# Projection operands of the differential attention held as fp32r pairs instead of f16 pairs

## The edit

Seven SBUF tensors of the differential attention change their type from f16 to fp32r: both parts of the projection weights, both parts of the transposed x, the two-part rows of the projection bias and of the output bias, and the rows of ones that multiply them. The remainders are now what fp32r rounding leaves. The matmuls themselves, their order, shapes and number stay.

```diff
--- before.py
+++ after.py
@@ -1479,8 +1479,8 @@
         nm = Names(nc, ctx, tag)
         qkv_bias, wo_bias, head_w, lam_in = later.qkv_bias, later.wo_bias, later.head_w, later.lam_in
         rope_cos, rope_sin = later.rope_cos, later.rope_sin
-        wqkv_hi = nm.sb("wqkv_hi", [P, QKV], F16)
-        wqkv_lo = nm.sb("wqkv_lo", [P, QKV], F16)
+        wqkv_hi = nm.sb("wqkv_hi", [P, QKV], F32R)
+        wqkv_lo = nm.sb("wqkv_lo", [P, QKV], F32R)
         wo = nm.sb("wo", [P, P], F32)
         ident_bf = nm.sb("ident_bf", [P, P], BF16)
         ident_h = nm.sb("ident_h", [P, P], F16)
@@ -1494,11 +1494,11 @@
         var = nm.sb("var", [P, 2], F32)
         rstd = nm.sb("rstd", [P, 2], F32)
         xn = nm.sb("xn", [P, 2, P], F32)
-        xT_hi = nm.sb("xT_hi", [P, S], F16)
-        xT_lo = nm.sb("xT_lo", [P, S], F16)
-        bias_rows = nm.sb("bias_rows", [2 * LO, QKV], F16)
-        two_ones = nm.sb("two_ones", [2 * LO, P], F16)
-        wo_rows = nm.sb("wo_rows", [2 * LO, P], F16)
+        xT_hi = nm.sb("xT_hi", [P, S], F32R)
+        xT_lo = nm.sb("xT_lo", [P, S], F32R)
+        bias_rows = nm.sb("bias_rows", [2 * LO, QKV], F32R)
+        wo_rows = nm.sb("wo_rows", [2 * LO, P], F32R)
+        two_ones = nm.sb("two_ones", [2 * LO, P], F32R)
         v_new = nm.sb("v_new", [P, 2, HEADS, HD], F32)
         v = nm.sb("v", [P, 2, 2, HEADS, PACK], F32)
         by_cos = nm.sb("by_cos", [P, 2, 2 * MAPS, HD], F32)
@@ -1883,14 +1883,14 @@
             statistics(0)
             dve.wait_ge(later.diff_in, later.DIFF_LOADS)
             once(nc.vector.tensor_copy(wqkv_hi[:], later.wqkv[:]))
-            nc.vector.tensor_tensor(wqkv_lo[:], later.wqkv[:], wqkv_hi[:], ALU.subtract)
+            nc.vector.tensor_tensor(wqkv_lo[:], later.wqkv[:], wqkv_hi[:].bitcast(F32), ALU.subtract)
 
             def prepare_bias():
-                once(nc.vector.memset(two_ones[:], 0.0))
-                for row in (0, LO):
-                    nc.vector.memset(two_ones[row:row + 1], 1.0)
+                once(nc.vector.memset(two_ones[:].bitcast(F32), 0.0))
+                nc.vector.memset(two_ones[0:1].bitcast(F32), 1.0)
+                nc.vector.memset(two_ones[LO:LO + 1].bitcast(F32), 1.0)
                 once(nc.vector.tensor_copy(bias_rows[:], qkv_bias[0:2 * LO]))
-                nc.vector.tensor_tensor(bias_rows[LO:2 * LO], qkv_bias[LO:2 * LO], bias_rows[LO:2 * LO],
+                nc.vector.tensor_tensor(bias_rows[LO:2 * LO], qkv_bias[LO:2 * LO], bias_rows[LO:2 * LO].bitcast(F32),
                                         ALU.subtract).then_inc(prepared, 1)
 
             def prepare_packs():
@@ -1905,7 +1905,7 @@
                 nc.vector.tensor_copy(mask[:], later.causal[:].unsqueeze(1).broadcast_to([P, 4, P]))
                 nc.vector.tensor_scalar(wo[:], later.diff_wo[:], head_w[:, 0:1], 1.0 - LAMBDA_INIT, ALU.mult, ALU.mult)
                 once(nc.vector.tensor_copy(wo_rows[:], wo_bias[0:2 * LO]))
-                nc.vector.tensor_tensor(wo_rows[LO:2 * LO], wo_bias[LO:2 * LO], wo_rows[LO:2 * LO], ALU.subtract)
+                nc.vector.tensor_tensor(wo_rows[LO:2 * LO], wo_bias[LO:2 * LO], wo_rows[LO:2 * LO].bitcast(F32), ALU.subtract)
                 if routed:
                     nc.vector.memset(going[:, :, 1:], 1.0)
                     nc.vector.memset(going[:, :, 0], 0.0)
@@ -2150,7 +2150,7 @@
                                 prepare_bias()
                         if u == 3:
                             dve.wait_ge(xT_hi_ready, A + 1)
-                            nc.vector.tensor_tensor(xT_lo[:], m_ps[:, 0, 0:S], xT_hi[:],
+                            nc.vector.tensor_tensor(xT_lo[:], m_ps[:, 0, 0:S], xT_hi[:].bitcast(F32),
                                                     ALU.subtract).then_inc(xT_ready, 1)
                             if below(A, 1):
                                 prepare_packs()
```

## The program it belongs to

```python
x = x + _L0_attn_ref(_layernorm(x), ...)

def _L0_attn_ref(x, Wq, bq, Wk, bk, Wv, bv, Wo, bo, ...):   # 16 heads, hd = 8
    q = (x @ Wq.T + bq)          # 256 columns
    k = (x @ Wk.T + bk)          # 256 columns
    v = (x @ Wv.T + bv)          # 128 columns
    ...
    q1, q2, k1, k2 = (_apply_rope(t, cos, sin) for t in (q1, q2, k1, k2))
    s1 = q1 @ k1.T * scale; s2 = q2 @ k2.T * scale
    a1 = softmax(where(causal, neg, s1)); a2 = softmax(where(causal, neg, s2))
    out = (a1 - lam * a2) @ v
    out = out * rsqrt(mean(out * out) + EPS) * head_norm_w * (1.0 - LAMBDA_INIT)
    return out @ Wo.T + bo
```

## Baseline

| | before |
|---|---|
| median of 3 runs | 1322.5 us (1322.21 to 1324.04) |
| profiled execution, its own time | 1324.04 us |
| its span | 1322.3 us, granted TensorE clock 0.921 |
| TensorE matmul busy | 1092.7 us (83%) |
| TensorE weight loads busy | 819.8 us (62%) |
| VectorE busy | 985.9 us (75%) |
| GpSimd busy | 856.6 us (65%) |
| ScalarE busy | 724.3 us (55%) |

### Its profile

One profiled execution on the slowest core, in us unless ns is written; L12 is line 12 of the kernel. 1 busy time (PEld: TensorE's weight loads), 2 busy tenths in 40 slices (PEclk: granted clock), 3 DMA queues, 4 the chain that ended last, 5 costly groups with the idle time before them and its releaser, 6 DMA issues. The chain is left out here.

```text
span 1322.3 us, 32967 instructions
## 1 busy us (share of the span) xinstructions
PE 1092.7 (83%) x11805; PEld 819.8 (62%) x11805; DVE 985.9 (75%) x2554; ACT 724.3 (55%) x1311; POOL 856.6 (65%) x1033
## 2 busy tenths in 40 slices
PE   2753996389999999999999988579994988999697
PEld 1432775156666666666666665368883875777577
DVE  6872885588888888989898875378885936888672
ACT  4721554446667676667666676335662744444174
POOL 4874777225667688878787887544774315889651
PEclk9886998589999999999999999679997898999989
DMA  8113431011110011111011010143323100000001
GB/s 258 45 48 106 112 106 53 26 39 26 26 25 20 20 30 34 33 30 33 25 34 34 24 28 12 43 132 93 105 74 115 36 1 0 1 1 1 0 25 40
DMA packets 63980, 62.78 MB, mean 47 GB/s; under 512 B 11088, under 2 KB 53488, under 8 KB 63440
## 3 DMA queue, kind: packets, MB, share of 16 engines
q1 hardware_dynamic: 54384, 39.66, 11.4%
q0 software_dynamic: 9440, 21.02, 4.7%
HBM read 28.10 MB, written 24.17 MB: 40 GB/s over the span
## 5 line engine op out<-in xcount | busy, mean ns | idle before, releaser
L1784 ACT ACTIVATE diff_prob<-diff_st_ps 128x512 f32<-128x512 f32 x384 | 227.8, 601 | 160.9 <-PE diff_st_ps L2227 154.2
L1933 DVE TENSOR_REDUCE diff_q_pack<-diff_s_ps 128x2 f16<-128x512 f32 (+1 forms) x384 | 262.1, 692 | 63.5 <-PE diff_s_ps L2210 60.9
L1719 POOL TENSOR_SCALAR_AFFINE_SELECT diff_prob<-diff_prob 128x256 f32<-128x256 f32 (+1 forms) x384 | 188.0, 497 | 121.9 <-ACT diff_prob L1784 119.6
L431 POOL DMA_INDIRECT exp_ys<-moe_y_sb,moe_dest x156 | 152.7, 979 | 86.8 <-ACT moe_y_sb L514 54.1
L2210 PE MATMUL diff_s_ps<-diff_k_one,diff_qT 128*128 128x128 f16 (+1 forms) x1024 | 149.8, 249 | 0.0
L2227 PE MATMUL diff_st_ps<-diff_qmT,diff_k_one 128*128 128x256 f16 (+1 forms) x1024 | 147.7, 248 | 0.3 <-ACT diff_prob L1784 0.2
L2250 PE MATMUL diff_ot_ps<-diff_prob,diff_v 128*32 128x128 f32 x3072 | 125.5, 282 | 9.1 <-POOL diff_prob L1719 6.8
L507 ACT ACTIVATE moe_h_hi<-moe_h 128x512 f16<-128x512 f32 x94 | 59.2, 630 | 88.2 <-DVE moe_h L737 88.2
L1686 POOL TENSOR_TENSOR diff_rms<-diff_ms,all_neghalf 128x8 f32<-128x8 f32 x64 | 105.0, 1641 | 3.7 <-DVE diff_ms L1957 2.8
L2210 PEld LDWEIGHTS diff_s_ps<-diff_k_one,diff_qT 128*128 128x128 f16 x1024 | 90.7, 99 | 22.2 <-issue 0.7
L2250 PEld LDWEIGHTS diff_ot_ps<-diff_prob,diff_v 128*32 128x32 f32 x3072 | 73.3, 110 | 44.5 <-issue 23.3
(11 more groups left out here) (390 smaller groups left out, 3069.8 us busy)
## 6 DMA issues: line engine op xcount, KB each, us to landing
moe_xg<-exp_xs SPq DMA_DIRECT2D x78, 130.0 KB, 2.3
diff_k_one<-diff_kT SPq DMA_DIRECT2D x128, 64.0 KB, 2.0
diff_yg<-exp_ys SPq DMA_DIRECT2D x14, 256.0 KB, 3.0
fetched_yg<-exp_ys SPq DMA_DIRECT2D x7, 512.0 KB, 3.9
exp_ys<-moe_y_sb,moe_dest POOLq DMA_INDIRECT x156
all_x<-in_x SPq DMA_DIRECT2D x4, 512.0 KB, 5.1
moe_up<-in_w SPq DMA_DIRECT2D x16, 128.0 KB, 3.9
out<-all_x SPq DMA_DIRECT2D x8, 256.0 KB, 2.3
```

The source lines that it names most:

```text
L431: nc.gpsimd.indirect_dma_start(out=ew.ys, out_offset=bass.IndirectOffsetOnAxis(ap=dest[:, s, j:j + 1], axis=0), in_=y_sb[:, s % YR, j], in ...
L1719: nc.gpsimd.affine_select(out=pr, in_=pr, compare_op=ALU.is_ge, fill=0.0, base=0, pattern=[[0, n], [1, P]], channel_multiplier=-1).then_in ...
L1784: nc.scalar.activation(prob[:, u % RING], st_ps[:, u % 2], ACT.Exp, scale=SCALE).then_inc(exp_ready, 1)
L1933: nc.vector.tensor_reduce(q_pack[:, par, j, m0:m0 + n, 3 * HD], s_ps[:, u % 2].rearrange("p (m k) -> p m k", m=n), op=ALU.max, axis=AX.X, ...
```

## Measured

New time over old: 1.0078, so slower.

The changed kernel takes 1333.27 us (median of 6 runs, 1329.9 to 1339.29) against 1322.51 us of the kernel before beside it. The ratio is 1.0078, with a 95% interval of 1.0063 to 1.0093: 10.8 us by the medians, a small slowdown that is clear of the noise. The profiled execution took 1332.19 us with a span of 1330.4 us, against 1324.04 and 1322.3 us.

A forecast was written before the change was run, and what follows sets the result against it. TensorE was taken to bound the differential attention stage. Terms of 0.3, 0.2 and 0.3 us made 0.8 us a batch, 13 us over sixteen, cut to 9 us for idle time: 1331.5 us, range 1323 to 1346.

The forecast's parts named there:

- TensorE sets the pace, so that added work lands mostly on the path: Differential attention stage: TensorE busy 102.20 of 110 us, VectorE next at 98.37; slower projection and output-bias matmuls mostly lengthen the kernel.
- Wide fp32r matmuls stream at nearly the f16 rate: Sixteen projection matmuls a batch: 0.45 against 0.42 ns a column, plus perhaps 0.02 us each, 0.3 us a batch.
- The rival by which 256 and 384 columns go at the plain f32 price: Projection matmuls in fp32r add over 5 us a batch, ending beyond 1400 us; chance one in twenty.
- Exposed loads: Matmuls where weights change between 64 and 128 rows expose their load; an estimated 0.2 us a batch.
- Narrow fp32r at the plain f32 price: Two 128-column output-bias matmuls a batch: up to 0.5 us added if at the f32 price; 0.3 us taken.
- The dear price that the prediction held against it: Output bias: plain f32 work of the same 128 columns holds the array 0.42 us, against 0.16 us in f16.
- How much the waits give back: TensorE's idle time in the stage, 7.8 us per 110 us, takes some of the added 13 us, leaving 9 us.

## Afterwards

### Why the prediction was right in the total and off in its terms

The main cause of the slowdown is weight loads in fp32r that can't run beside the matmul ahead of them, because the bias matmuls use 64 rows of the array and their neighbours 128. Each costs about 0.1 us more than in f16. The projection of a tile took 1.41 us in f16 and 1.87 us in fp32r, and with bias operands of 128 rows 1.08 and 1.27 us: the price of fp32r fell from 0.46 to 0.19 us, with one exposed load of 0.09 us left at the head. With everything left in fp32r and only the bias operands grown to 128 rows, the kernel took 1318.9 us, ratio 0.9966 (0.9951 to 0.9981) to the kernel before, instead of 1333.3 us, ratio 1.0078 (1.0063 to 1.0093). That step also took away 0.10 us at each change of rows that f16 pays as well, so the 14.4 us are more than the price of fp32r.

- **That TensorE sets the pace, so that added work lands mostly on the path: the sign right, the premise only in part.** VectorE and ScalarE convert at the same speed as before (0.42 and 0.40 us for a transposed x), and the kernel became slower by 10.8 us where 9 us were forecast, at 1333.3 us where 1331.5 us were. But VectorE sets the pace as much. In fp32r with bias operands of 128 rows TensorE had 9 us less to do than before over twelve turns, and they became only 0.7 us shorter, as a wait for VectorE grew from 3.0 to 8.9 us.
- **Wide fp32r matmuls stream at nearly the f16 rate: right, and booked too high.** The prediction read it from the 512-column matmuls of a later layer and booked 0.02 us for each of sixteen loads, 0.3 us a turn. Hidden loads showed 0.01 to 0.02 us, but half of the sixteen are exposed; the distances without an exposed load grew by 0.09 us a turn in all. The rival by which 256 and 384 columns go at the plain f32 price, beyond 1400 us, did not come true: from high by low to low by high 384 columns took 0.18 us.
- **Exposed loads: mis-sized, four times too small.** The prediction saw that loads are exposed where 64 rows meet 128 and put 0.2 us a turn on them. There are four of them in each tile's projection, at 0.10 to 0.11 us each, so about 0.8 us a turn, and two more of 0.09 us at the output bias. The estimate had no row behind it, although the trace of the kernel before had two: the bias matmul of 256 columns takes 0.21 us in f16 where two of the products behind it take 0.11 to 0.12, which marks the place, and two fp32r loads in the linear attention start 0.12 us apart, which prices it:

```profile
1150.64 0.19 PEld L2737 LDWEIGHTS lin_v_ps<-lin_xT_hi,lin_w_hi 128*128 128x128 f32 x1
1150.76 0.19 PEld L2737 LDWEIGHTS lin_v_ps<-lin_xT_lo,lin_w_hi 128*128 128x128 f32 x1
```

- **Narrow fp32r at the plain f32 price: wrong in mechanism.** The prediction took 0.3 us a turn for the two output-bias matmuls of 128 columns. They grew by 0.09 us each, and that is the load again: with 128 rows the bias and the product behind it take 0.33 us in fp32r and in f16 alike. The dear price that the prediction held against it, 0.42 us for the f32 product of the same columns, held exposed loads itself: next to a bias of 128 rows that product took 0.19 us in the fp32r kernel and 0.28 us in the f16 one.
- **How much the waits give back: the right kind, too little of it.** The prediction let idle time take 4 of 13 us. TensorE's real addition was 1.10 us a turn or 17.6 us, and 6.8 us of it did not arrive. In twelve turns at full clock 13.2 us of added work lengthened the kernel by 5.6 us. The largest visible part is the wait for VectorE's rotation ahead of the transpose at L2380, 6.3 us before and 0.2 us after. With half of the change (bias in f16, products in fp32r) TensorE had 0.52 us more a turn, and the kernel took 1327.07 us, ratio 1.0027; with the other half it had 0.60 us more and took 1325.07 us, ratio 1.0012. The two together make half of the whole effect, which fits a slack of about half a microsecond a turn.

The sum that was too small (13 us instead of 17.6 us) and the absorption that was too small (4 us instead of 6.8 us) partly cancel, and inside the sum the 0.3 us each for wide and narrow matmuls stood in for part of the missing loads. So it was in part luck that the time was met this closely.

Open: the profiled pair differs by 8.1 us in span and the medians by 10.8 us. In that pair 3.3 us arose in the first three turns, where the clock was still rising and stood at 0.74 instead of 0.83 in one stretch, and the last turns gave 1.5 us back at a higher clock. No run separated the moment at which the clock rises from the change itself. The mean granted clock of an execution was 0.918 to 0.932 with the change and 0.920 to 0.929 without, so the clock as a whole does not account for the difference. The forecast that 128 rows in f16 would be faster was not borne out either: 1322.42 us, ratio 0.9999 (0.9979 to 1.0018), though TensorE's projection fell from 1.41 to 1.08 us a tile. Three of its turns were 1.5 to 3 us longer than the rest in the profile. In those three a multiply on VectorE that starts just ahead of a GpSimd addition took 3.03 us instead of 1.28 us, and TensorE waited 1.95 us behind it; that this is the cause was read from one trace and not tested.

### What to carry to other kernels

A change of operand type is priced by the weight loads that stand exposed, and those are found in the timeline of weight loads: one that starts together with its own matmul was not hidden. A small matmul with fewer rows between full ones, such as a bias, exposes its own load and that of its neighbour; padding its contraction to 128 rows with zeros costs no columns and took all but one of the exposed loads of a projection away here. Whether that makes a kernel faster is another matter: in fp32r it did (1333.3 to 1318.9 us), in f16 it did not (1322.75 and 1322.42 us), and TensorE's waits for VectorE grew instead. When two engines run nearly level, work added to one of them is paid for only beyond the slack of each turn, so half of a change may cost far less than half of its time.

### What the runs showed of the hardware

- Behind an exposed weight load of 128 rows the next load started 0.11 us later in fp32r and 0.02 us later in f16, at the full clock (547.38 to 547.49 us and 545.65 to 545.67 us).
- Loads ran beside matmuls of the same row count (128 behind 128: matmuls of 256 columns 0.12 us apart in fp32r, 0.11 us in f16) and not across a change between 64 and 128 rows. There the bias matmul of 256 columns took 0.31 us in fp32r and 0.21 us in f16, and the fp32r one behind it 0.22 us. The Trainium skill ("TensorE: Matmul & The Clock Gate", section "The mechanism") says that a load is pulled ahead of matmuls in flight when its row group does not conflict or when it targets the background weight buffer, and further down that loads overlap only when the row group differs. The loads here overlapped with equal rows, so for them the measurement decides against the second sentence.
- In f16 each change between 64 and 128 rows inside the projection cost 0.10 us, although the load itself is short: 1.41 us with a bias of 64 rows, 1.08 us with one of 128.
- An fp32r matmul of 128 columns cost no more than the f16 one: with the f32 product behind it 0.33 us in either type, once the load was hidden.
- A VectorE multiply of 128x256 f32 took 0.43 us with no GpSimd instruction beside it, 1.26 to 1.28 us in most turns, where it starts about 0.28 us behind a GpSimd addition of 1.26 us, and 3.03 us where it started 0.19 us ahead of that addition and three more GpSimd instructions followed.
